# Last two pairs of a transformer kernel: right convolution taps and rounding change engines, the row maximum moves, and the last pair's end is done in parts

### What does this kernel compute?

```python
def act_quant(x):
    scale = 127.0 / jnp.clip(jnp.max(jnp.abs(x), axis=-1, keepdims=True), 1e-05)
    return jnp.clip(jnp.round(x * scale), -128, 127) / scale

def bit_linear(x, w):            # weights are quantized to -1, 0, 1 times one scale
    ...
    return jnp.einsum('bsd,hd->bsh', xq, wq)

h = bit_linear(x, w1)                                     # 256 -> 1024
h = depthwise_conv1d(h.transpose(0, 2, 1), conv_w, conv_b) # three taps along the tokens
h = jax.nn.silu(h.transpose(0, 2, 1))
return bit_linear(h, w2)                                  # 1024 -> 256
...
h = h + _L1_ffn_ref(_layernorm(h, axis=-1), ...)
```

### Which lines change?

For the last two pairs the right tap is computed on ScalarE, in eight instructions behind the middle taps, in place of one on VectorE; the rounding goes from two ScalarE instructions to VectorE (one instruction for the pair before the last). The maximum over the hidden values is taken at the end of the step before, ahead of the sum of the pair before. For the last pair the addition of the right taps, the tanh and the gating are done in two halves, the scaling in four parts, and the rounding in parts on ScalarE (two) and VectorE (two); the output product waits for the parts, its second item goes to another bank, and each item is added and stored by itself. The products without use ahead of the turning of the maximum are dropped for the pair before the last and changed for the last pair.

```diff
--- before.py
+++ after.py
@@ -79,6 +79,7 @@
     i=[("attend1", 3)],
 )
 HIDDEN_BANKS = "cefc"
+LAST = PAIRS - 1
 GROUPS = [(0, 2), (2, 4), (4, 6), (6, 8)]
 
 
@@ -273,8 +274,12 @@
         taps = [cut(4), cut(5)]
         chunk = lambda v, j: v[:, j // 2, :, :, j % 2]
         flat = lambda v: v.rearrange("p a b t r -> p (a b t r)")
+        flat4 = lambda v: v.rearrange("p b t r -> p (b t r)")
         tokens = lambda v, t0, t1: v[:, :, :, t0:t1, :].rearrange("p a b t r -> p (a b) (t r)")
         zb = ffn[:, 3 * NW:3 * NW + NW // 2].bitcast(BF16).rearrange("p (j b t) -> p j b t", j=HFC, b=2)
+        ffn_sum = lambda p, b: banks["e"][0:T, 0:D] if (p, b) == (LAST, 1) else banks["b"][0:T, b * D:(b + 1) * D]
+        turned_max_of = lambda p: turned_max if p < LAST else banks["f"][0:T, 0:2 * 128].rearrange("t (b n) -> t b n", b=2)
+        int_part = lambda g: zb[:, 2 * g:2 * g + 2, :, 0:T]
         f_raw = [sb("f_raw1", [128, KC * HF]), sb("f_raw2", [128, HFC * D])]
         f_abs = sb("f_abs", [128, 2])
         f_mean = sb("f_mean", [128, 2])
@@ -348,7 +353,8 @@
         v_rows_projected = sem("v_rows_projected")
         o_bias_made = sem("o_bias_made")
         FN = ("quant_chain quantized scale1_made diag1_made spread1_made hidden_made conv_mid left_made right_made conv_added tanh_made "
-              "z_made zmax_made max_turned diag2_chain diag2_made scale2_made spread2_made z_rounded z_int ffn_made out_stored").split()
+              "z_made zmax_made max_turned diag2_chain diag2_made scale2_made spread2_made z_rounded z_int ffn_made out_stored "
+              "part_scaled part_rounded part_int_a part_int_d first_added").split()
         F = {n: sem(f"ffn_{n}") for n in FN}
 
         block = ctx.enter_context(nc.Block())
@@ -469,9 +475,13 @@
                 sp.dma_start(out[bass.ds(2 * p, 2)].rearrange("b t d -> t b d"),
                              h[:, bass.ds(2 * p, 2), :]).then_inc(F["out_stored"], 16)
 
-            for p in range(PAIRS):
+            for p in range(LAST):
                 store_rows(p)
-            sp.wait_ge(F["out_stored"], 16 * PAIRS)
+            sp.wait_ge(F["first_added"], 1)
+            sp.dma_start(out[2 * LAST], row_of(LAST, 0)).then_inc(F["out_stored"], 16)
+            sp.wait_ge(BS[1]["b"], read_after(BANKS1, "b", "ffn_out", LAST))
+            sp.dma_start(out[2 * LAST + 1], row_of(LAST, 1)).then_inc(F["out_stored"], 16)
+            sp.wait_ge(F["out_stored"], 16 * (PAIRS + 1))
             sp.wait_ge(text_in, 16 * PAIRS)
             sp.wait_ge(expert_w_in, 16 * 3)
 
@@ -824,6 +834,25 @@
                     act.activation(chunk(yc, j), chunk(hs, j), ACT.Identity, bias=conv[:, 3, j:j + 1],
                                    scale=conv[:, 1, j:j + 1]).then_inc(F["conv_mid"], 1)
 
+            def right_tap(p):
+
+                wait(act, F["conv_added"], 2 * p)
+                for j in range(HFC):
+                    ins = act.activation(chunk(taps[1], j)[:, :, 0:T - 1], chunk(hs, j)[:, :, 1:T], ACT.Copy, scale=conv[:, 2, j:j + 1])
+                ins.then_inc(F["right_made"], 1)
+
+            def round_parts(p):
+
+                for g in range(2):
+                    act.wait_ge(F["part_scaled"], g + 1)
+                    act.activation(flat4(z[:, g]), flat4(z[:, g]), ACT.Identity,
+                                   bias=cf[:, CF.at("rounding")][:, 0:1]).then_inc(F["part_rounded"], 1)
+                act.wait_ge(F["ffn_made"], p)
+                for g in range(2):
+                    act.wait_ge(F["part_rounded"], g + 1)
+                    act.activation(int_part(g), z[:, g].rearrange("p b t r -> p r b t"), ACT.Identity,
+                                   bias=cf[:, CF.at("rounding")][:, 1:2]).then_inc(F["part_int_a"], 1)
+
             def round_up(p):
 
                 act.wait_ge(BK["d"], read_after(order, "d", "spread2", p))
@@ -849,9 +878,15 @@
 
             def tanh(p):
 
-                act.wait_ge(F["conv_added"], 2 * (p + 1))
                 wait(act, F["z_int"], p)
-                act.activation(flat(z), flat(yc), ACT.Tanh, scale=0.5).then_inc(F["tanh_made"], 1)
+                if p < LAST:
+                    act.wait_ge(F["conv_added"], 2 * (p + 1))
+                    act.activation(flat(z), flat(yc), ACT.Tanh, scale=0.5).then_inc(F["tanh_made"], 1)
+                else:
+                    for k in range(2):
+                        act.wait_ge(F["conv_added"], 2 * (p + 1) + k)
+                        act.activation(flat(z[:, 2 * k:2 * k + 2]), flat(yc[:, 2 * k:2 * k + 2]), ACT.Tanh,
+                                       scale=0.5).then_inc(F["tanh_made"], 1)
 
             def move_quantized(p):
 
@@ -878,13 +913,15 @@
                     move_pt_h(s - 2, 0)
                     move_pt_g(s - 2, 0)
                     move_v(S, BK, s - 2)
-                if live(s, 6, PAIRS):
+                if live(s, 6, LAST - 1):
                     round_up(s - 6)
+                if s - 6 == LAST:
+                    round_parts(LAST)
                 if live(s, 3, PAIRS):
                     move_ot(S, BK, s - 3, 1)
                 if live(s, 2, PAIRS):
                     move_pt_h(s - 2, 1)
-                if live(s, 6, PAIRS):
+                if live(s, 6, LAST - 1):
                     round_down(s - 6)
                 if live(s, 2, PAIRS):
                     move_pt_g(s - 2, 1)
@@ -921,6 +958,8 @@
                     norm1(s)
                 if live(s, 4, PAIRS):
                     middle_tap(s - 4, 3)
+                if s - 4 in (LAST - 1, LAST):
+                    right_tap(s - 4)
                 if live(s, 1, PAIRS):
                     exp_scores(s - 1, 0)
                 if live(s, 0, PAIRS):
@@ -1215,6 +1254,8 @@
                 dve.wait_ge(F["hidden_made"], len(GROUPS) * p + g + 1)
                 dve.wait_ge(BK["d"], read_after(order, "d", "spread1", p))
                 wait(dve, F["conv_mid"], HFC * (p - 1) + j1)
+                if p == LAST:
+                    dve.wait_ge(F["right_made"], p)
                 dve.tensor_tensor(
                     hs[:, g].rearrange("p b t r -> p r b t"),
                     banks[bank][:, 0:(j1 - j0) * 2 * TP].rearrange("p (j b t) -> p j b t", b=2, t=TP)[:, :, :, 0:T],
@@ -1244,17 +1285,19 @@
 
                 dve.wait_ge(F["right_made"], p + 1)
                 dve.wait_ge(F["conv_added"], 2 * p + 1)
-                dve.tensor_tensor(tokens(yc, 0, T - 1), tokens(yc, 0, T - 1), tokens(taps[1], 0, T - 1),
-                                  ALU.add).then_inc(F["conv_added"], 1)
+                for g in ([slice(0, 4)] if p < LAST else [slice(0, 2), slice(2, 4)]):
+                    dve.tensor_tensor(tokens(yc[:, g], 0, T - 1), tokens(yc[:, g], 0, T - 1), tokens(taps[1][:, g], 0, T - 1),
+                                      ALU.add).then_inc(F["conv_added"], 1)
 
             def gate_hidden(p):
 
-                dve.wait_ge(F["tanh_made"], p + 1)
-                dve.scalar_tensor_tensor(flat(z), flat(z), 1.0, flat(yc), ALU.add, ALU.mult).then_inc(F["z_made"], 1)
+                for k, g in enumerate([slice(0, 4)] if p < LAST else [slice(0, 2), slice(2, 4)]):
+                    dve.wait_ge(F["tanh_made"], p + 1 + k)
+                    dve.scalar_tensor_tensor(flat(z[:, g]), flat(z[:, g]), 1.0, flat(yc[:, g]), ALU.add, ALU.mult).then_inc(F["z_made"], 1)
 
             def hidden_max(p):
 
-                dve.wait_ge(F["z_made"], p + 1)
+                dve.wait_ge(F["z_made"], p + 1 if p < LAST else p + 2)
                 wait(dve, F["max_turned"], p)
                 dve.tensor_reduce(zmax[:].rearrange("p b t -> p (b t)"), z.rearrange("p a b t r -> p (b t) a r"), mybir.AxisListType.XY, ALU.max,
                                   apply_absolute_value=True).then_inc(F["zmax_made"], 1)
@@ -1264,6 +1307,32 @@
                 dve.wait_ge(F["spread2_made"], p + 1)
                 zv = z.rearrange("p a b t r -> p a (b t) r")
                 dve.tensor_tensor(zv, zv, spread_cols[1].unsqueeze(1).unsqueeze(3).broadcast_to([128, HFC // 2, 2 * T, 2]), ALU.mult).then_inc(BK["d"], 1)
+
+            def scale_parts(p):
+
+                dve.wait_ge(F["spread2_made"], p + 1)
+                for g in range(4):
+                    zv = z[:, g].rearrange("p b t r -> p (b t) r")
+                    dve.tensor_tensor(zv, zv, spread_cols[1].unsqueeze(2).broadcast_to([128, 2 * T, 2]), ALU.mult
+                                      ).then_inc(F["part_scaled"] if g < 3 else BK["d"], 1)
+
+            def round_gated(p):
+
+                dve.wait_ge(BK["d"], read_after(order, "d", "spread2", p))
+                wait(dve, F["ffn_made"], p)
+                dve.tensor_scalar(zb[:, :, :, 0:T].rearrange("p (a r) b t -> p a r b t", r=2),
+                                  z.rearrange("p a b t r -> p a r b t"), MAGIC, -MAGIC, ALU.add, ALU.add).then_inc(F["z_int"], 1)
+
+            def round_parts(p):
+
+                dve.wait_ge(F["ffn_made"], p)
```

(53 more changed lines are left out.)

### What does the profiler show before the change?

One profiled execution on the slowest core, in us unless ns is written; L12 is line 12 of the kernel. 1 busy time (PEld: TensorE's weight loads), 2 busy tenths in 40 slices (PEclk: granted clock), 3 DMA queues, 4 the chain that ended last, 5 costly groups with the idle time before them and its releaser, 6 DMA issues.

```text
span 824.9 us, 20790 instructions
## 1 busy us (share of the span) xinstructions
PE 755.1 (92%) x7213; PEld 696.7 (84%) x7213; DVE 584.5 (71%) x1446; ACT 458.9 (56%) x1047; POOL 384.6 (47%) x521
## 2 busy tenths in 40 slices
PE   4999999999999957899998998999999999999665
PEld 3999999999999946899997988888888888888464
DVE  1467777777778743244322368999999999999884
ACT  1455555545555441222212567788888888887542
POOL 1434545455555541222215678566666666653000
PEclk9999999999999978899999899999999999999688
DMA  6325331000000302777720000000000000000000
GB/s 178 100 67 210 62 62 27 13 8 9 9 14 11 99 14 57 207 210 213 206 72 14 13 11 9 8 16 16 16 17 15 16 16 16 16 10 8 12 8 14
DMA packets 27440, 43.27 MB, mean 52 GB/s; under 512 B 10549, under 2 KB 21722, under 8 KB 26826
## 3 DMA queue, kind: packets, MB, share of 16 engines
q1 hardware_dynamic: 17930, 33.03, 14.3%
q0 software_dynamic: 5808, 5.63, 3.1%
q10 hardware_dynamic: 3600, 3.28, 1.2%
HBM read 34.04 MB, written 7.88 MB: 51 GB/s over the span
## 4 chain that ended last, share of the span: by engine, by line
PE 59%; DVE 22%; issue 10%; DMA 5%; ACT 2%; POOL 1%; SPq 1%; DVEq 0%; ACTq 0%; POOLq 0%
PE bank_h L1555 6%; PE bank_d L1555 5%; PE bank_f L1531 4%; PE bank_e L1531 4%; PE bank_b L1518 4%; PE bank_a L1507 4%; PE bank_e L1712 3%; PE bank_g L1540 3%; PE bank_c L1566 3%; PE bank_c L1724 3%; PE bank_f L1712 3%; PE bank_d L1724 3%; PE bank_c L1507 2%; DVE w L1266 2%; DVE diff L951 2%
## 5 line engine op out<-in xcount | busy, mean ns | idle before, releaser
L500 POOL TENSOR_TENSOR qbd<-qt,consts_f 128x560 f32<-128x560 f32 x128 | 164.2, 1288 | 169.8 <-PE bank_e L1531 89.9
L647 ACT ACTIVATE prob<-diff 112x345 f32<-112x345 f32 x128 | 62.4, 487 | 33.1 <-DVE diff L951 32.9
L1555 PE MATMUL bank_h<-values,pt 69*69 69x68 f32 x1024 | 75.5, 228 | 3.0 <-ACT pt L664 2.7
L1555 PEld LDWEIGHTS bank_h<-values,pt 69*69 69x69 f32 x1024 | 71.0, 144 | 4.0 <-ACT pt L653 3.4
L1531 PEld LDWEIGHTS bank_e<-kt,qbd 128*112 128x112 f32 x640 | 72.2, 180 | 1.2
L1555 PEld LDWEIGHTS bank_d<-values,pt 69*69 69x69 f32 x1024 | 70.5, 143 | 2.2
L1531 PEld LDWEIGHTS bank_f<-kt,qbd 128*112 128x112 f32 x640 | 72.3, 180 | 0.0
L1531 PE MATMUL bank_e<-kt,qbd 128*112 128x69 f32 x640 | 71.9, 260 | 0.0
L1531 PE MATMUL bank_f<-kt,qbd 128*112 128x69 f32 x640 | 71.8, 260 | 0.0
L1555 PE MATMUL bank_d<-values,pt 69*69 69x68 f32 x1024 | 71.8, 226 | 0.0
L653 ACT ACTIVATE pt<-bank_g 69x336 f32<-69x336 f32 x128 | 57.5, 449 | 21.3 <-PE bank_g L1540 18.8
(11 more groups left out here) (205 smaller groups left out, 1886.5 us busy)
## 6 DMA issues: line engine op xcount, KB each, us to landing
w<-in_w SPq DMA_DIRECT2D x25, 512.0 KB, 4.0
w<-in_w SPq DMA_DIRECT2D x1, 4096.0 KB, 14.0
patches<-in_patches SPq DMA_DIRECT2D x16, 222.0 KB, 2.6
expert_results<-prob ACTq DMA_DIRECT2D x25, 128.0 KB
expert_rows<-x SPq DMA_DIRECT2D x16, 138.0 KB
out<-h SPq DMA_DIRECT2D x16, 138.0 KB
f_raw<-in_f SPq DMA_DIRECT2D x2, 1024.0 KB, 8.3
wqkv<-in_wqkv SPq DMA_DIRECT2D x2, 768.0 KB
```

The source lines that it names most:

```text
L500: pool.tensor_tensor(qbd[u % 2][:], q.broadcast_to([128, NG, HPB, QG]), head_mask.unsqueeze(1).unsqueeze(3).broadcast_to([128, NG, HPB, QG ...
L647: act.activation(prob[u % 2][:], diff[u % 2][:], ACT.Exp, scale=DH ** -0.5).then_inc(S["prob_made"], 1)
L1555: ins = mm(heads_out[b][:, hd * (DH + 1):(hd + 1 + AHEAD) * (DH + 1)], pt[u % 2][:, i, :, :].rearrange("k g q -> k (g q)")[:, 0:T], values ...
```

### How fast was the old version?

| | before |
|---|---|
| median of 3 runs | 827.87 us (825.71 to 828.71) |
| the profiled execution's own time | 826.7 us |
| span of the profile | 824.9 us |
| TensorE busy | 755.1 us (92%) |
| VectorE (DVE) busy | 584.5 us (71%) |
| ScalarE (ACT) busy | 458.9 us (56%) |
| GpSimd (POOL) busy | 384.6 us (47%) |
| steps 20 and 21 begin on VectorE at | 795.2 and 810.6 us |

### Faster or slower?

New time over old: 0.9938, so faster.

The changed kernel took 822.16 us (median of 19 runs) against 825.71 us of the kernel before (also 19 runs). The ratio of after to before over all these runs is 0.9938, 95% interval 0.9923 to 0.9953, which stands for about 5.1 us. It is not the ratio of the two medians, which lie 3.55 us apart (the means 4.7 us); each kernel's own runs spread over 6 to 7 us.

A forecast was written before the change was run, and what follows sets the result against it. The end was taken as set by a VectorE, ScalarE and TensorE chain in the last 45 us. Step 20's 3.1 us, step 21's 1.9 and the store's 0.2 gave 5.2 to 5.6 us saved: 822.5 us, range 819.8 to 825.8.

The forecast's parts named there:

- The last three steps are a chain of waits: Last 45 us: nothing left to overlap, a chain through VectorE, ScalarE and TensorE sets the end; shortening one hand-over shortens the run.
- Steps 19 and 20: Forecast's step 20 term, including the maximum's move into step 19: about 3.1 us saved.
- the maximum's move into step 19: Maximum of the pair before the last moves into 1.15 us of VectorE idle time; 0.7 us counted.
- the maximum ahead of the sum in step 20: Maximum goes ahead of VectorE's output-product wait and the addition: 1.75 us saved, 0.35 us coming back ahead of the next reduction.
- The tanh: Step 20, VectorE's 1.09 us wait ahead of the gating: halves let tanh run beside addition and gating, 1.0 us saved.
- The rounding on VectorE: Rounding entering VectorE, estimated 1.3 us, cancels the right tap of 1.28 us that leaves it.
- Eight right taps on ScalarE: Should cost 3.5 us, twice four middle taps' 1.73 us, ending about when VectorE asks for them.
- Step 21: Last step: about 1.9 us saved, scaling to last addition 4.9 us instead of 6.76, output product 2.45 us after scaling's start.
- The strongest way to the other side: Right taps cost 3.5 us more in each of two steps, last output product 1.9 us more: about 831 us.
- The smaller last store: At the end of step 21, the smaller last store may give 0.2 us.

### Why the total was right although two of its terms were not

The forecast was 822.5 us, 5.2 to 5.6 us less than before, and the kernel took 822.16 us; counted from VectorE's first work in the third last step, the trace is 5.71 us shorter. Direction and total were right, but two terms were far off, one too small and one too large, and they cancelled. That the time itself was met to 0.4 us holds more luck: the forecast was taken off 827.87 us, the median of 3 runs, and the kernel before has a median of 825.71 us over 19, so the medians differ by 3.55 us where the ratio of all runs stands for 5.1.

- **The last three steps are a chain of waits, so removing waits pays.** Right. VectorE's busy time over the whole span is 584.5 us before and 583.4 after; what went are its waits: 1.15 us for the output product in step 19, 1.30 us for the turned maximum, 1.09 us for the tanh and 0.88 us for the output product in step 20. One of 0.66 us for the tanh in step 19 came in.
- **Steps 19 and 20: forecast 3.1 us, measured 5.25 us** (33.83 to 28.58 us from the third last pair's maximum to the last pair's scaling). The step that failed is the account of step 20's waits: the forecast left out the 1.30 us that VectorE waits for the turned maximum of the pair before the last, because 8 products without use, 2.23 us in the trace before, stood ahead of the turning and the change drops them. The turned maximum is reduced 1.38 us sooner after the start of the step's first scaling (0.70 us behind it, 2.08 before). With the 8 products put back the wait was there again, 1.39 us. The forecast also counted 0.7 us for the maximum's move into step 19, and that stretch became 1.64 us shorter: 1.11 us from the start of the gating on, nearly the whole wait of 1.15 us, and 0.53 us ahead of it, where the right tap left VectorE. Against that, the maximum ahead of the sum in step 20 brought less than the forecast's 1.4 us: gating to last scaling became 0.84 us shorter. The tanh was sized rightly: the stretch from the right tap's addition to the gating is 1.00 us shorter.
- **The rounding on VectorE: estimated 1.3 us from the scaling of equal size, measured 0.74 us.** The scaling reads two tensors, the rounding one tensor and constants. The Trainium skill, VectorE: DVE Perf Modes, section "Mode 2×_2P — use both read ports for one tensor", says that a 32-bit operation on one tensor in SBUF can go at twice the rate and one on two tensors can't; the trace agrees, with 0.74 us against 1.28 us of the addition of two tensors of nearly the same size.
- **Eight right taps on ScalarE: estimated 3.5 us, measured 2.59 us** (0.32 us each, where a middle tap with bias takes 0.42). In step 19 ScalarE's rounding began 0.8 us later behind the scaling than before because of them, which the forecast ignored. With the exchange of taps and rounding undone the time did not change (ratio to before 0.9939, interval 0.9920 to 0.9957, against 0.9938 with it).
- **Step 21: forecast 1.9 us saved, measured 0.28 us lost.** This is the step that failed outright. The forecast took the output product 2.45 us after the scaling's start, behind 11 products without use at their old price of 2.62 us. After the change TensorE idles 2.2 us ahead of the last maximum's turning and 1.6 us behind it, the granted clock falls to 0.50 (1.2 GHz), the 11 products take 4.90 us, and the output product begins 4.45 us after the scaling's start. With 14 whole products in that gap, in place of 4 whole and 12 small ones, the clock stayed at 1.00, the 11 took 2.62 us again, and the stretch from the scaling to the last addition was 4.68 us, close to the 4.9 forecast; that kernel ran at 0.9902 (0.9879 to 0.9926) of the time before. The Trainium skill, TensorE: Matmul & The Clock Gate, section "What's actually happening", says that half rate is the default and that activity releases the throttle; the runs agree on the activity, with 0.50 behind the gap and 1.00 where it was filled.
- **The strongest way to the other side** had the taps at twice their estimate and the last output product at the lower clock, at 1.9 us more. The taps came cheaper. The clock did fall, but under the products without use; the output product itself took 2.1 us. At the lower clock it costs 1.7 us more by the trace before (3.62 us in step 19, 1.94 in step 21).
- **The smaller last store: forecast 0.2 us, measured 0.7 us**: 3.27 us from the last addition to the end, against 3.97 us with the last pair's work and store whole and 4.01 us before.

The main cause of the gain is that VectorE's waits in steps 19 and 20 went: of the 5.71 us that the trace became shorter, 5.25 us lie ahead of the last pair's scaling. Which edit brought how much is known less well. The maximum ahead of the sum, with TensorE's side of it (8 products without use dropped, the last maximum turned in a bank of its own), made the runs 2.0 us faster (0.7 to 3.4) when done alone on the kernel before. With the halves and the last pair's parts and items added to that, and the exchange between the engines still left out, they were 5.0 us faster (3.6 to 6.6), all of the gain: these brought about 3 us more. The exchange brought nothing on balance. With the last pair whole again the ratio was 0.9957 in place of 0.9938, and the trace 1.4 us longer, by the second addition and the larger store. The rounding in parts brought nothing, since the product waited for TensorE and not for its data.

The order with TensorE's side of it made the trace 4.0 us shorter, twice what the runs gained. Of this 1.1 us is the clock of that one execution: in step 19, in code that it shares with the kernel before, the output product took 1.94 us in place of 3.62, so that the sum would not have waited for it in its old place either. The 2.9 us left lie within the runs' interval.

Two things stay open. How much of that part is the maximum and how much the dropped products isn't settled: each put back by itself cost only 0.2 and 0.5 us of the trace, as the clock moved the other way. Nor is it shown what makes the clock fall. With the order alone TensorE idled only 0.57 us ahead of the last turning, with the exchange undone only 0.11 us, and in both the clock fell too, later: the 11 products took 4.25 and 4.24 us. With 0.47 us idle behind 14 whole products it stayed. So the length of that gap alone does not decide it.

### What carries over to other kernels?

In a pipeline's last steps look at what each engine waits for, and put the work that the next step's chain begins with ahead of work that nobody waits for; together with dropping products that stood ahead of it, that made the runs 2.0 us faster here, and moving work between engines nothing. Products that only keep TensorE busy are part of the chain wherever real work stands behind them on TensorE: price them at the lower clock too, and after a change ask whether a gap ahead of them has grown. When an experiment undoes one part, compare stretch by stretch, since a saving ahead of a clock change can be given back behind it, and look first whether the two traces had the same clock in the code that they share.

### What did the runs show of the hardware that was not expected?

An output product that takes 1.94 us after pauses of 0.22 to 1.49 us took 3.24 to 3.62 us in steps 19 and 20 where TensorE had idled 2.77 to 3.25 us ahead of it. So the same kernel part has two lengths, and a delay upstream can pay for itself: in the kernel with the maximum behind the sum, products at the lower clock (4.90 us) ran on until the output product was due, which then took 1.94 us. Cutting an operation on VectorE in two was nearly free: 1.36 us for two halves of the right tap's addition, against 1.29 us whole, and 1.38 against 1.31 us for the gating.
